# One kernel of gated delta attention and ternary FFN: Q's squares moved to GpSimd and TensorE, and a new order of steps on all engines

## The diff under test

`qT` and its squares on ScalarE are gone. GpSimd squares each group of Q (`sq`), TensorE multiplies the squares, head by head, by a column of ones into 16 columns of an idle PSUM bank (`qs`), and VectorE copies the 16 columns once (`qsum`). The first `out` waits for that copy, as it writes into the same bank. TensorE also gets 12 products whose result nobody reads (`warm.12`) between `proj.Z.3` and `LM.0.0`. The lists of all engines but SyncE's are in a new order from the last projections on; on GpSimd `kroot`, `lift` and `place` now come before `kp`.

```diff
 "tensor":
-        proj.Q.6 proj.Q.7 proj.V.0 proj.V.1 proj.V.2 proj.V.3 qT.0 proj.V.4 proj.V.5 proj.V.6 proj.V.7 qT.1
-        proj.Z.0 proj.Z.1 proj.Z.2 proj.Z.3 LM.0.0 LM.0.1 MY.0.0 MY.0.1 kq.0 vT.0.0 qT.2 vT.0.1 kq.1 LM.1.0
-        LM.1.1 LM.0.2 LM.0.3 MY.1.0 MY.1.1 MY.0.2 MY.0.3 kq.2 vT.1.0 LM.1.2 LM.1.3 vT.1.1 MY.1.2 vT.2.0 ye.0
-        vT.2.1 ye.1 MY.1.3 qT.3 kq.3 total st.0 st.1 kS.0 ye.2 eg.3 kS.1 vT.3.0 vT.3.1 yo.0 yo.1 o.0 o.1 ye.3
+        proj.Q.6 proj.Q.7 proj.V.0 proj.V.1 proj.V.2 proj.V.3 proj.V.4 proj.V.5 proj.V.6 proj.V.7 proj.Z.0
+        proj.Z.1 proj.Z.2 proj.Z.3 warm.12 LM.0.0 LM.0.1 MY.0.0 MY.0.1 kq.0 LM.1.0 kq.1 vT.0.0 vT.0.1 LM.0.2
+        LM.0.3 LM.1.1 MY.1.0 MY.1.1 MY.0.2 MY.0.3 LM.1.2 LM.1.3 vT.1.0 kq.2 vT.1.1 vT.2.0 qs.0 MY.1.2 ye.0
+        vT.2.1 ye.1 MY.1.3 qs.1 kq.3 st.0 eg.3 total st.1 qs.2 kS.0 ye.2 vT.3.0 qs.3 kS.1 vT.3.1 yo.0 yo.1 o.0
+        o.1 ye.3 st.2 st.3 kS.2 kS.3 oT.0 oT.1 yo.2 yo.3 o.2 o.3 out.0 oT.2 out.1 oT.3 out.2 out.3
 "scalar":
-        proj.Q.4 pack.3.0 xp exp_set eg.0 proj.Q.5 proj.Q.6 proj.Q.7 proj.V.0 proj.V.1 kroot.0 silu_set silu.Q.0
-        silu.Q.1 tap.2.0 proj.V.2 proj.V.3 silu.Q.2 tap.2.1 tap.2.2 tap.2.3 silu.Q.3 proj.V.4 proj.V.5 exp_set
-        eg.1 eg.2 egl kroot.1 qT.0 proj.V.6 proj.V.7 tap.2.4 tap.2.5 tap.2.6 silu_set z.0 tap.2.7 z.1 z.2 z.3
-        silu.Q.4 place.3 place.2 LM.0.0 LM.0.1 qT.1 silu.Q.5 silu.Q.6 MY.0.0 silu.V.0 silu.Q.7 silu.V.1 MY.0.1
-        wsum.0 vT.0.0 vT.0.1 qT.2 LM.1.0 LM.1.1 silu.V.2 LM.0.2 LM.0.3 wsum.1 silu.V.3 MY.0.2 MY.1.0 MY.0.3
-        MY.1.1 LM.1.2 silu.V.4 LM.1.3 silu.V.5 vT.1.0 vT.1.1 vT.2.0 MY.1.2 wsum.2 vT.2.1 MY.1.3 st.0 silu.V.6
-        qT.3 st.1 silu.V.7 exp_set eg.3 yo.0 yo.1 vT.3.0 vT.3.1 o.0 o.1 fac.0 st.2 fac.1 st.3 oT.0 oT.1 yo.2
+        proj.Q.4 pack.3.0 xp exp_set eg.0 proj.Q.5 proj.Q.6 proj.Q.7 proj.V.0 kroot.0 silu_set proj.V.1 proj.V.2
+        silu.Q.0 silu.Q.1 silu.Q.2 tap.2.0 proj.V.3 tap.2.1 silu.Q.3 proj.V.4 exp_set eg.1 kroot.1 egl eg.2
+        proj.V.5 tap.2.2 tap.2.3 tap.2.4 proj.V.6 tap.2.5 silu_set z.0 proj.V.7 tap.2.6 silu.Q.4 silu.Q.5 z.1
+        z.2 tap.2.7 place.3 z.3 LM.0.0 LM.0.1 silu.Q.6 silu.V.0 silu.Q.7 place.2 MY.0.0 MY.0.1 silu.V.1 wsum.0
+        vT.0.0 vT.0.1 LM.1.0 LM.0.2 LM.1.1 LM.0.3 MY.1.0 wsum.1 MY.0.2 silu.V.2 MY.0.3 silu.V.3 silu.V.4 MY.1.1
+        LM.1.2 silu.V.5 vT.1.0 LM.1.3 vT.1.1 wsum.2 vT.2.0 MY.1.2 MY.1.3 vT.2.1 st.0 silu.V.6 st.1 silu.V.7
+        exp_set eg.3 yo.0 yo.1 vT.3.0 vT.3.1 o.0 o.1 fac.0 st.2 fac.1 st.3 oT.0 yo.2 oT.1 yo.3 o.2 fac.2 o.3
 "vector":
-        pack.3.3 blocks sub.0.31 flip.1 flip.0 proj.V.0 proj.V.1 proj.V.2 YX.0.0 kq.0 kq.1 YX.0.1 proj.V.3
-        proj.V.4 proj.V.5 kq.2 YX.0.2 YX.0.3 proj.V.6 proj.V.7 ye.0 ye.1 kq.3 total kS.0 kS.1 ye.2
-        below.0 digits.0 fac.0 ye.3 fac.1 o.0 o.1 kS.2 kS.3 below.1 digits.1 fac.2 o.2 fac.3 o.3
+        pack.3.3 blocks sub.0.31 flip.1 flip.0 proj.V.0 proj.V.1 proj.V.2 kq.0 kq.1 YX.0.0 YX.0.1 proj.V.3
+        proj.V.4 proj.V.5 YX.0.2 proj.V.6 YX.0.3 kq.2 proj.V.7 ye.0 ye.1 total kq.3 kS.0 kS.1 qsum below.0 ye.2
+        digits.0 fac.0 ye.3 fac.1 o.0 o.1 kS.2 kS.3 below.1 digits.1 fac.2 o.2 fac.3 o.3 below.2 digits.2
 "gpsimd":
-        pack.2.2 pack.2.3 pack.3.2 proj.Q.2 proj.Q.3 proj.Q.4 proj.Q.5 proj.Q.6 kroot.0 proj.Q.7 place.0 kp.0
-        lift.0 lift.1 kp.1 kp.2 kroot.1 place.1 kp.3
+        pack.2.3 pack.3.2 proj.Q.2 proj.Q.3 proj.Q.4 proj.Q.5 proj.Q.6 proj.Q.7 kroot.0 kroot.1 lift.0 lift.1
+        place.0 place.1 sq.0 sq.1 sq.2 kp.0 kp.1 sq.3 kp.2 kp.3
...
+            def squares(g):                                    # GpSimd
+                pool.wait_ge(silu_done[Q], silus(Q, g))
+                if g:
+                    pool.wait_ge(q_filled, g)
+                q = chunks(Q, g, 1)
+                pool.tensor_tensor(q_squares[:], q, q, ALU.mult).then_inc(q_squared, 1)
...
+                elif name == "qs":                             # TensorE
+                    if g == 0:
+                        projected(max(t for t in range(len(PROJ)) if t % N_PROJ_BANKS == WARM_BANK - PROJ_BANK))
+                    pe.wait_ge(q_squared, g + 1)
+                    for j in range(HG):
+                        h = HG * g + j
+                        ins = pe.matmul(q_sums[:, h:h + 1], q_squares[:, j], ones[:, 0:1], start=True, stop=True)
+                    ins.then_inc(q_filled, 1)
...
-                if name == "qT":                               # ScalarE
-                    if g:
-                        act.wait_ge(q_summed, g)
-                    ps = filled(step)
-                    for j in range(HG):
-                        ins = act.activation(junk_q[:, j], ps[:, j, :], ACT.Square, accum_out=qss[:, g, j:j + 1])
-                    ins.then_inc(q_summed, 1)
...
+                elif name == "qsum":                           # VectorE
+                    dve.wait_ge(q_filled, NG)
+                    dve.tensor_copy(qss[:].rearrange("p g h -> p (g h)"), q_sums).then_inc(q_summed, 1)
```

More of the change, by code:

```diff
@@ L40 @@
         gram.2.0 gram.2.1 kT.3 proj.Q.2 kU.3 gram.3.0 proj.Q.3 gram.3.1 proj.Q.4 eg.0 eg.1 eg.2 proj.Q.5
-        proj.Q.6 proj.Q.7 proj.V.0 proj.V.1 proj.V.2 proj.V.3 qT.0 proj.V.4 proj.V.5 proj.V.6 proj.V.7 qT.1
-        proj.Z.0 proj.Z.1 proj.Z.2 proj.Z.3 LM.0.0 LM.0.1 MY.0.0 MY.0.1 kq.0 vT.0.0 qT.2 vT.0.1 kq.1 LM.1.0
-        LM.1.1 LM.0.2 LM.0.3 MY.1.0 MY.1.1 MY.0.2 MY.0.3 kq.2 vT.1.0 LM.1.2 LM.1.3 vT.1.1 MY.1.2 vT.2.0 ye.0
-        vT.2.1 ye.1 MY.1.3 qT.3 kq.3 total st.0 st.1 kS.0 ye.2 eg.3 kS.1 vT.3.0 vT.3.1 yo.0 yo.1 o.0 o.1 ye.3
-        st.2 st.3 kS.2 kS.3 oT.0 oT.1 yo.2 yo.3 o.2 o.3 out.0 oT.2 out.1 oT.3 out.2 out.3""",
+        proj.Q.6 proj.Q.7 proj.V.0 proj.V.1 proj.V.2 proj.V.3 proj.V.4 proj.V.5 proj.V.6 proj.V.7 proj.Z.0
+        proj.Z.1 proj.Z.2 proj.Z.3 warm.12 LM.0.0 LM.0.1 MY.0.0 MY.0.1 kq.0 LM.1.0 kq.1 vT.0.0 vT.0.1 LM.0.2
+        LM.0.3 LM.1.1 MY.1.0 MY.1.1 MY.0.2 MY.0.3 LM.1.2 LM.1.3 vT.1.0 kq.2 vT.1.1 vT.2.0 qs.0 MY.1.2 ye.0
+        vT.2.1 ye.1 MY.1.3 qs.1 kq.3 st.0 eg.3 total st.1 qs.2 kS.0 ye.2 vT.3.0 qs.3 kS.1 vT.3.1 yo.0 yo.1 o.0
+        o.1 ye.3 st.2 st.3 kS.2 kS.3 oT.0 oT.1 yo.2 yo.3 o.2 o.3 out.0 oT.2 out.1 oT.3 out.2 out.3""",
     "scalar": """
@@ L49 @@
         kU.1 proj.Q.1 kT.1 silu.K.5 kC.1 silu.K.6 silu.K.7 kT.2 kU.2 kC.2 kT.3 kU.3 kC.3 proj.Q.2 proj.Q.3
-        proj.Q.4 pack.3.0 xp exp_set eg.0 proj.Q.5 proj.Q.6 proj.Q.7 proj.V.0 proj.V.1 kroot.0 silu_set silu.Q.0
-        silu.Q.1 tap.2.0 proj.V.2 proj.V.3 silu.Q.2 tap.2.1 tap.2.2 tap.2.3 silu.Q.3 proj.V.4 proj.V.5 exp_set
-        eg.1 eg.2 egl kroot.1 qT.0 proj.V.6 proj.V.7 tap.2.4 tap.2.5 tap.2.6 silu_set z.0 tap.2.7 z.1 z.2 z.3
-        silu.Q.4 place.3 place.2 LM.0.0 LM.0.1 qT.1 silu.Q.5 silu.Q.6 MY.0.0 silu.V.0 silu.Q.7 silu.V.1 MY.0.1
-        wsum.0 vT.0.0 vT.0.1 qT.2 LM.1.0 LM.1.1 silu.V.2 LM.0.2 LM.0.3 wsum.1 silu.V.3 MY.0.2 MY.1.0 MY.0.3
-        MY.1.1 LM.1.2 silu.V.4 LM.1.3 silu.V.5 vT.1.0 vT.1.1 vT.2.0 MY.1.2 wsum.2 vT.2.1 MY.1.3 st.0 silu.V.6
-        qT.3 st.1 silu.V.7 exp_set eg.3 yo.0 yo.1 vT.3.0 vT.3.1 o.0 o.1 fac.0 st.2 fac.1 st.3 oT.0 oT.1 yo.2
-        yo.3 o.2 fac.2 o.3 fac.3 oT.2 oT.3""",
+        proj.Q.4 pack.3.0 xp exp_set eg.0 proj.Q.5 proj.Q.6 proj.Q.7 proj.V.0 kroot.0 silu_set proj.V.1 proj.V.2
[5 more added lines that the diff above has]
+        exp_set eg.3 yo.0 yo.1 vT.3.0 vT.3.1 o.0 o.1 fac.0 st.2 fac.1 st.3 oT.0 yo.2 oT.1 yo.3 o.2 fac.2 o.3
+        fac.3 oT.2 oT.3""",
     "vector": """
@@ L60 @@
         gram.0.0 gram.0.1 knorm.1 gram.1.0 gram.1.1 knorm.2 gram.2.0 gram.2.1 knorm.3 gram.3.0 gram.3.1 pack.3.1
-        pack.3.3 blocks sub.0.31 flip.1 flip.0 proj.V.0 proj.V.1 proj.V.2 YX.0.0 kq.0 kq.1 YX.0.1 proj.V.3
-        proj.V.4 proj.V.5 kq.2 YX.0.2 YX.0.3 proj.V.6 proj.V.7 ye.0 ye.1 kq.3 total kS.0 kS.1 ye.2
-        below.0 digits.0 fac.0 ye.3 fac.1 o.0 o.1 kS.2 kS.3 below.1 digits.1 fac.2 o.2 fac.3 o.3
-        below.2 digits.2""",
+        pack.3.3 blocks sub.0.31 flip.1 flip.0 proj.V.0 proj.V.1 proj.V.2 kq.0 kq.1 YX.0.0 YX.0.1 proj.V.3
+        proj.V.4 proj.V.5 YX.0.2 proj.V.6 YX.0.3 kq.2 proj.V.7 ye.0 ye.1 total kq.3 kS.0 kS.1 qsum below.0 ye.2
+        digits.0 fac.0 ye.3 fac.1 o.0 o.1 kS.2 kS.3 below.1 digits.1 fac.2 o.2 fac.3 o.3 below.2 digits.2""",
     "gpsimd": """
-        clear fours rows.0 rows.1 rows.2 rows.3 preset masks.0 masks.1 masks.2 masks.3 consts proj.Q.0
-        proj.Q.1 pack.0.0 pack.0.1 pack.0.2 pack.0.3 pack.1.0 pack.1.1 pack.1.2 pack.1.3 pack.2.0 pack.2.1
-        pack.2.2 pack.2.3 pack.3.2 proj.Q.2 proj.Q.3 proj.Q.4 proj.Q.5 proj.Q.6 kroot.0 proj.Q.7 place.0 kp.0
-        lift.0 lift.1 kp.1 kp.2 kroot.1 place.1 kp.3""",
+        clear fours rows.0 rows.1 rows.2 rows.3 preset masks.0 masks.1 masks.2 masks.3 consts proj.Q.0 proj.Q.1
+        pack.0.0 pack.0.1 pack.0.2 pack.0.3 pack.1.0 pack.1.1 pack.1.2 pack.1.3 pack.2.0 pack.2.1 pack.2.2
```

(39 more changed lines are left out.)

## What the kernel has to compute

```python
x = x + layernorm(attn(layernorm(x)))
x = x + layernorm(ffn(layernorm(x)))      # ternary weights: w_up, w_gate, w_down

def attn(h):
    q, k, v, z = split(h @ W_qkvz)        # 16 heads of 128 each
    q, k, v = silu(causal_conv4(q, k, v)) # each channel with its 4 taps
    beta = sigmoid(b_gate); g = -exp(A_log) * softplus(a + dt_bias)
    q = q * rsqrt(sum(q * q, -1) + eps) * 128 ** -0.5      # l2norm, scaled
    k = k * rsqrt(sum(k * k, -1) + eps)
    core = chunk_gated_delta_rule(q, k, v, g, beta)
    # per chunk: inv = (I + strict_lower(beta k k^T decay))^-1, u = inv v_beta, w = inv k_beta e^gc,
    #            out = (q e^gc) S + (q k^T decay) (u - w S), S carried to the next chunk
    core = norm_weight * core * rsqrt(mean(core ** 2) + eps) * silu(z)
    return core @ W_out
```

## The kernel as it stood

| what | value |
|---|---|
| time, median of 3 (range) | 150.14 us (150.12 to 150.62) |
| the profiled execution: its time | 150.7 us |
| its span on the slowest core (all cores) | 149.0 us (147.5 to 149.0) |
| PE busy | 134.9 us (91%) |
| DVE busy | 121.4 us (82%) |
| ACT busy | 115.3 us (77%) |
| POOL busy | 75.1 us (50%) |
| chain that ended last, by engine | PE 47%, ACT 36%, DVE 9%, issue 4% |
| POOL multiply of 128x512 by 128x512 (L479), x4 | mean 1876 ns, 1.27 to 3.55 us |
| GpSimd between its last tap of Q and the end of its last `kp` | 76.1 to 112.5 us, of that 12.8 us busy |

### One profiled run, no edit

The page is one execution under the profiler, slowest core; times in us unless marked ns, Lnnn a source line. Parts: engine busy times, 40 slices in busy tenths (PEclk is TensorE's granted clock), DMA queues, the critical chain, the costliest instruction groups (busy, mean ns, idle before and its releaser), DMA issues.

```text
span 149.0 us, 3325 instructions; the slowest of 8 cores (147.5 to 149.0 us)
## 1 busy us (share of the span) xinstructions
PE 134.9 (91%) x1084; PEld 118.8 (80%) x1084; DVE 121.4 (82%) x365; ACT 115.3 (77%) x347; POOL 75.1 (50%) x124
## 2 busy tenths in 40 slices
PE   7899999798999999999559999779999999999990
PEld 7878786597998888843159999579999999888980
DVE  0637998899699999999999579999469698497663
ACT  3134799999996569999999999999788955721981
POOL 7743999459988999999970490840011000000000
PEclk9999999999999999999985699968999999999999
DMA  3792762733103755451008980000044000000000
GB/s 113 166 310 84 225 204 24 265 138 67 74 4 141 165 177 170 129 156 56 0 0 284 235 328 7 0 4 0 2 133 154 1 0 4 0 0 0 4 0 35
DMA packets 3888, 14.38 MB, mean 97 GB/s; under 512 B 416, under 2 KB 928, under 8 KB 3488
## 3 DMA queue, kind: packets, MB, share of 16 engines
q1 hardware_dynamic: 3872, 14.17, 31.3%
HBM read 14.04 MB, written 0.13 MB: 95 GB/s over the span
## 4 chain that ended last, share of the span: by engine, by line
PE 47%; ACT 36%; DVE 9%; issue 4%; DMA 2%; DVEq 0%; ACTq 0%
PE work L636 9%; PE proj L602 8%; PE pair L636 8%; DVE chan_k L361 5%; PE proj L820 5%; ACT chan_v L907 4%; PE proj L636 4%; ACT L1046 3%; PE work L654 3%; ACT ffn_low L1111 2%; DMA x_sb<-in_x 2%; ACT chan_k L907 2%; ACT raw_v L919 2%; ACT L1048 2%; ACT Lneg L1002 2%
## 5 line engine op out<-in xcount | busy, mean ns | idle before, releaser
L602 PE MATMUL proj<-yo,w_raw 128*128 128x256 f32 (+1 forms) x192 | 37.8, 348 | 1.5 <-DVE chan_k L361 1.4
L602 PEld LDWEIGHTS proj<-yo,w_raw 128*128 128x128 f32 x192 | 31.4, 190 | 6.0 <-DVE chan_k L361 2.4
L361 DVE SCALAR_TENSOR_TENSOR chan_v<-raw_v,small,chan_v 128x255 f32<-128x255 f32 (+2 forms) x48 | 23.0, 551 | 0.1
L361 DVE SCALAR_TENSOR_TENSOR chan_k<-proj,small,chan_k 128x255 f32<-128x255 f32 (+2 forms) x48 | 19.0, 474 | 1.2 <-ACT chan_k L907 1.1
L479 POOL TENSOR_TENSOR chan_q<-chan_q,eg 128x512 f32<-128x512 f32 x4 | 7.5, 1876 | 23.5 <-PE pair L654 12.5
L456 POOL TENSOR_TENSOR chan_q<-chan_q,shifted 128x256 f32<-128x256 f32 x24 | 17.6, 733 | 1.9
L451 POOL TENSOR_TENSOR shifted<-raw_q,small 128x256 f32<-128x256 f32 x24 | 14.9, 622 | 0.0
L1172 DVE TENSOR_TENSOR pair<-prod,pair 128x110 f32<-128x110 f32 (+30 forms) x56 | 12.2, 260 | 0.2
L1167 DVE TENSOR_TENSOR prod<-lb,pair 128x110 f32<-128x110 f32 (+30 forms) x56 | 12.0, 251 | 0.3
L907 ACT ACTIVATE chan_k<-proj,small 128x256 f32<-128x256 f32 x16 | 6.6, 472 | 3.6 <-PE proj L602 3.6
L602 PE MATMUL proj<-w_raw,yo 128*128 128x512 f32 x16 | 7.6, 605 | 1.3 <-ACT zs L1057 1.1
(11 more groups left out here) (297 smaller groups left out, 381.7 us busy)
## 6 DMA issues: line engine op xcount, KB each, us to landing
w_raw<-in_w_pieces SPq DMA_DIRECT2D x16, 512.0 KB, 4.3
ffn_raw<-in_w_ffn SPq DMA_DIRECT2D x3, 1024.0 KB, 11.2
w_o<-in_w_out SPq DMA_DIRECT2D x4, 512.0 KB, 4.8
x_sb<-in_x SPq DMA_DIRECT2D x1, 256.0 KB, 3.5
small<-in_small SPq DMA_DIRECT2D x1, 144.5 KB, 3.2
out<-x_sb SPq DMA_DIRECT2D x1, 128.0 KB, 1.7
```

Source lines behind the costliest of these rows:

```text
L361: engine.scalar_tensor_tensor(out=acc, in0=src, scalar=w_conv[:, s, h, TAPS - 1 - back:TAPS - back], in1=acc, op0=ALU.mult, op1=ALU.add).t ...
L602: ins = pe.matmul(ps, a, b, start=(i == 0), stop=(i == len(terms) - 1))
```

## Forecast, written ahead of the run

ScalarE was taken to bound the kernel from 54 to 97 us, TensorE afterwards. 3.1 us off ScalarE, less 0.6 us of idle products and some tenths for the order, was summed to 2.6 us less: 147.5 us, range 145.2 to 149.6.

## Timing with the edit

The kernel now needs 1.1% more time.

The changed kernel takes 151.91 us (median) against 150.3 us for the kernel before in the same comparison: ratio 1.0109, 95% interval 1.0085 to 1.0133. Forecast were 147.5 us and a range of 145.2 to 149.6 us. In some executions the cores of one die run at a lower granted clock and take longer; the ratios and the spans given here leave those cores and executions out.

The account below looks back on a forecast made before the run.

Parts of the forecast that it names:

- ScalarE holds the end from 54 to 97 us, TensorE from 97 us: ScalarE bounds the time until 97 us, busy 12.81 of the last 13 us; afterwards TensorE, busy 24.96 of 25 us.
- Three groups of squares before 97 us, 3.1 us, leave ScalarE's chain, less 0.6 us for the idle products: Before 97 us ScalarE's chain loses three groups at 1.03 us each, 3.1 us; idle products on TensorE cost 0.6 us.
- GpSimd's squares fit into its idle 23 us: Four squares on GpSimd, 1.9 us each, fit its idle time, none ahead of a step TensorE needs soon.
- Some tenths in the new order: The engines' reordered lists were to cost some tenths of a us, taken off ScalarE's saving.
- 16 products at 0.12 us against four turns at 0.59 us, about even: On TensorE, 16 one-column products at 1.9 us replace four transposes of Q at 2.4 us, about even.
- Fuller gaps keep the clock up: TensorE's clock, 0.73 from 72 and 0.88 from 97 us, falls less; 2 us counted, only letting ScalarE's saving through.
- The strongest way to the other side: TensorE takes over at once, clock falls, `qs` awaits slowed squares: 1.5 us net loss, 151.6 us; slower by over 0.5%: 0.10.

## Review

### Why the prediction was wrong

**Main cause.** The kernel became 1.1% slower because the engines that took the work paid for it where the end is set. TensorE now sums the squares by products with a column of ones (column products). Three of their four groups lie behind 101 us, where TensorE holds the end, in place of one transposed group of Q; the last two groups alone cost 1.58 us between the first state product and the first product of the outputs (`yo`). And GpSimd's lifts, copies and squares ran beside VectorE's taps of V, which made VectorE the limit up to 101 us, so that of ScalarE's saving only 0.8 us reached the first state product. With each group of products cut to one (three heads' sums left out) and GpSimd held off the last taps, the kernel took 1.000 times the kernel before (0.997 to 1.003), 1.2 to 1.6 us less than the changed one. With GpSimd's lifts held off the first taps as well, cores 4 to 7 took another 1.1 us less. No kernel that computes all the sums got rid of the loss, so the price of the products is shown only by kernels that leave three heads' sums out.

**"ScalarE holds the end from 54 to 97 us, TensorE from 97 us."** Right for the kernel before. Left out was VectorE, busy 12.00 of the 12 us from 54 us and 11.29 of the 12 us from 72 us; there was no more room than that for a change that slows it.

**"Three groups of squares before 97 us, 3.1 us, leave ScalarE's chain, less 0.6 us for the idle products."** This step failed too. The chain before holds only two of the three groups, 2.06 us; while ScalarE squared the second one, from 78.21 us, the chain ran through TensorE:

```profile
78.23 1.93 PE pair L636 x16
87.16 1.03 ACT junk_q L962 x8
```

ScalarE did get free (9.53 us busy in place of 11.38 from 72 to 84 us), but VectorE took the chain at once: its first 18 taps took 12.17 us in place of 9.39. At the first state product 0.8 us of the 2.5 us was left, with two groups of column products already paid.

**"GpSimd's squares fit into its idle 23 us."** This step failed. GpSimd's idle time is not free time: it is where VectorE's taps run at 0.40 us each, and where both work, one of the two stands still. In the changed kernel it was VectorE: each of the first two squares held one tap for 1.25 us, and with the copies beside them the first 18 taps took 0.68 us each. A sign of it was in the kernel before, where the first five of these taps, beside GpSimd's last taps of Q and a copy, took 4.2 us, and the next 13 at 0.40 us each. I had only the price for GpSimd in view, a multiply of 128x512 at 1.27 us alone and up to 3.55 us beside the taps. With the squares put into the old order, either VectorE's second 18 taps took 12.24 us in place of 8.20 (three cores) or one of GpSimd's squares took 2.89 to 4.54 us in place of 1.04 (five cores), and the kernel 3.3% more.

**"Some tenths in the new order."** This step failed. The sum (3.1 less 0.6 is 2.5, and it has 2.6) counts the new order as about 0.1 us gained. The new order with its idle products, with the squares left on ScalarE, took 1.7% more than the kernel before (1.0139 to 1.0204), 2.6 us; moving the squares in this order then gave 0.6% back, 0.9 us, and not 3.1.

**"16 products at 0.12 us against four turns at 0.59 us, about even."** This step failed twice. The size: 0.12 us was the chain's piece of one product that hid partly behind its neighbours; four in a row take 0.79 to 0.98 us, 0.20 to 0.24 us each, while most groups of four turned heads take 0.44 us. The place: totals were compared over the whole kernel, but two of the four turns had lain before 84 us and three of the four groups now lie behind 101 us. By place it is 2.56 us against 0.59 us.

A product with one column still loads 128 columns of weights: the trace has a weight load of 192 ns for each record, and two records per product against one per turned head. The Trainium skill, "TensorE: Matmul & The Clock Gate", section "LDWEIGHTS (loading the stationary operand)", puts a load's time in ns at its columns divided by 1.2, which gives an estimate of 107 ns here and 0.85 us for the eight loads of a group. The trace agrees for the group, 0.79 to 0.98 us; the single record of a load is longer, 192 ns, and overlaps its neighbours.

**"Fuller gaps keep the clock up."** Right in the profiled core: 1.00 from 72 to 111 us, where it was 0.73 and 0.88. On the other seven cores it was 1.00 from 97 to 111 us, but 0.74 to 0.87 somewhere between 72 and 97 us. It brought little, since TensorE then waited for VectorE (9.70 us busy of 13). Whether the 12 idle products did it was not tried alone.

**"The strongest way to the other side", 151.6 us.** The time was nearly met (151.91 us) by chance, as the way was another: TensorE did not take over before 97 us, the clock was higher than before, the column products did not wait for GpSimd, and its squares took at most 1.39 us. It was VectorE that the squares and lifts slowed.

**What stays open.** The new order with ScalarE's squares kept costs 1.7% against the kernel before. Its slow taps (13.46 us for the first 18) and a granted clock of 0.55 from 92 to 97 us go with it, but their shares were not taken apart; nor was it tried how much the place of ScalarE's second weight sum adds, ahead of two evictions that TensorE waits for (1.50 us once the taps were fast). Why VectorE stands still in one case and GpSimd in another stays open.

### What to carry to other kernels

Work that moves to an idle engine is priced by what runs beside it: where VectorE reads two inputs from SBUF beside a busy GpSimd, either its instruction gets longer (here a tap by 0.3 us to 0.9 us) or GpSimd's does (1.04 us became 4.54 us), so look for taps or multiplies of VectorE in GpSimd's "idle" stretch before filling it. Compare what an engine gains and loses stretch by stretch, not over the whole kernel; work that leaves a place with slack and comes back behind the place where the engine holds the end is all loss. And a product with one column costs a full weight load, so its price is read from several in a row, not from one in a chain.

### What the runs showed of the hardware that was not expected

- Making TensorE's work shorter made the kernel slower. With a quarter of the column products GpSimd started 1.1 us earlier, six taps of VectorE went from 2.44 to 4.24 us, TensorE waited 2.90 us, its granted clock fell to 0.56 from 105 to 111 us, and the spans of cores 4 to 7 grew by 4 us. One wait put on GpSimd took 5 us off again (148.2 to 148.9 us).
- A VectorE tap and GpSimd's 128x512 multiply do not run at once, and either may be the one that stands still: the tap took 1.26 us in place of 0.40 us, or the multiply 3.55 us in place of 1.27 us. With the squares in the old order both happened in one execution on different cores, and the cores' spans were alike (152.7 to 153.9 us and 152.0 to 153.7 us).
